# One program for the second MLP, the routing and the experts, in three parts of 20, 32 and 12 batches

## The chip, the cores and the metric

The kernel runs on one core of a Trainium2 chip. The metric is the device time of one execution in microseconds (us); the time of a kernel is the median of its runs.

## The reference, cut to what matters

64 batches of 128 rows with 128 columns (`x`) go through one layer: two attention blocks (self attention, then cross attention to a context of 77 rows with 64 columns), each followed by its own MLP, then a gated residual, then a mixture of experts. All of it is fp32.

```python
x = _ln(xx, ln1_g, ln1_b)
x = x + _mha(x, x, a1_...)            # attention and MLP 1
x = _ln(x, ln2_g, ln2_b)
x = x + _mha(x, ee, a2_...)           # attention and MLP 2; MLP: h = gelu(_ln(x_out) @ li2 + b); x_out + h @ li3 + b
# gated: y = x_in + tanh(g_xattn) * x ; z = _layernorm(y)
# experts: logits = z @ Wg ; the best two of 8 experts per row, weighted by the softmax over these two
# out = y + tanh(g_ffn) * sum over the two of share * (relu(z @ W1[e] + b1[e]) @ W2[e] + b2[e])
```

## The kernel before, in words

The program is a row of blocks, each with its own instruction stream for PE (matrix products), ACT, DVE, POOL and SP (DMA queue); a block begins when all engines have left the one before it. The order within an engine is the order in which the code issues; engines wait for each other on semaphores.

- `prepare`, `attention("a1")`, `mlp("a1")`, `attention("a2")`: not changed in their work.
- `mlp("a2")`: 16 groups of 4 batches. For a group PE transposes the normalised rows (L949), multiplies by li2 (L958), then by li3 (L968); ACT applies the gelu. DVE, per group: the logits of two groups back (L1164), statistics for the group four ahead (L1063), the outcome from PSUM (L1092), the gated residual into `x_next` (L1131), statistics of it (L1101, L1106, L1155), then it waits for POOL's power (L1191, the inverse root, which serves both norms), normalises the group four ahead (L1080) and `yhat` (L1119). ACT keeps `x_next` in `xr` and `yhat` in `xo` (L1039, L1042); PE transposes `yhat` and multiplies by the gate's weights (L979, L986). POOL has only a residual (L1184) and the power per group. Group 9's power starts at 1441.79 us, group 14's at 1487.97.
- `route`: one chain of dependent DVE operations over all 64 batches x 8 experts = 512 columns. It picks the best two experts of each row, counts rows per expert with two matmuls (L1279, L1280), and works out the slot of each row and the expert of each tile, in 4 parts of 16 batches. In a part every expert's rows fill whole tiles of 128 rows, so a part has 16 x 2 + 8 = 40 tiles.
- `experts`: POOL scatters a part's rows to `x_slots` in HBM by 32 indirect DMAs (one per batch and choice, L1443), all 4 parts in order, with the gathers of part 0 behind the scatter of part 2, and so on. SP loads tiles (L1492) and stores results (L1496). For each of the 160 tiles PE transposes (L1524), multiplies by W1 (L1534) and W2 (L1546); ACT copies and applies the relu (L1570, L1580); DVE copies the expert's weights three tiles ahead (L1609, L1611; the expert's number is loaded into registers for four tiles at once, L1601) and finishes the tile (L1619). PE, ACT, DVE and SP run this in hardware loops of four tiles. When a part's results are stored, POOL gathers them back with 32 indirect DMAs (L1457), DVE combines them into `xr` in two halves of 16 operations (L1640), and POOL stores a half to `out` (L1465).

## Time and profile before

| what | us |
|---|---|
| median of 3 runs (lowest, highest) | 1950.1 (1941.02, 1950.17) |
| the profiled execution, device time | 1948.07 |
| its span, from the first to the last instruction | 1946.3 |
| second MLP | 1333 to 1500 |
| routing and scatter of part 0 | 1500 to 1573.5 |
| 160 expert tiles | 1573.5 to 1889 |
| gathers, combine and store of the last part | 1889 to 1946.3 |

All rows further down are of this one execution. PE is the matrix engine, DVE the VectorE, ACT the ScalarE, POOL the GpSimd engine, SP the queue that issues DMAs. Busy time of an engine says nothing by itself: what a stage is worth is read from what the engines wait for in it.

### The profile page before, as it was taken

How to read it: one execution, taken by the hardware profiler on the slowest of the kernel's cores; microseconds unless marked ns; L12 is line 12 of the kernel's file. 1: busy time of each engine (PE TensorE's matmuls, PEld its weight loads, DVE VectorE, ACT ScalarE, POOL GpSimd, SP SyncE). 2: the span in 40 equal slices, each digit the busy share in tenths (PEclk: the TensorE clock that was granted, in tenths of full speed). 3: DMA queues.
4: the chain of work that ended last, by engine and by line, in shares of the span. 5: the costliest groups of instructions: out<-in, count | busy, mean ns of one | idle time of the engine just before them, and what ended most of it. 6: DMA issues, size and time to landing. Idle time of an engine off the chain costs nothing. (4 is left out here: it accounts for less than half of the span.)

```text
span 1946.3 us, 49934 instructions
## 1 busy us (share of the span) xinstructions
PE 1662.0 (85%) x16568; PEld 1245.2 (64%) x16568; DVE 1380.8 (71%) x4098; ACT 1190.7 (61%) x5399; POOL 1148.4 (59%) x1195
## 2 busy tenths in 40 slices
PE   3599999999997897799999999997996069999970
PEld 2256666666666665366767666765775069999970
DVE  1389999999886676388888888875776435676651
ACT  0288887878875442287778787763553047666650
POOL 3588888888754466466565656532221477775526
PEclk9799999999999899599999999988998579999995
DMA  3000000025000000000000000003000033434332
GB/s 87 17 7 13 7 12 8 8 86 144 2 2 2 1 2 1 7 6 4 5 4 5 5 4 4 2 2 115 28 28 17 28 94 117 119 112 125 103 85 81
DMA packets 111275, 72.88 MB, mean 37 GB/s; under 512 B 18208, under 2 KB 104224, under 8 KB 111072
## 3 DMA queue, kind: packets, MB, share of 16 engines
q1 hardware_dynamic: 97552, 46.92, 8.4%
q0 software_dynamic: 9824, 21.78, 3.9%
q8 instruction: 114, 1.87, 0.4%
q10 hardware_dynamic: 3696, 1.58, 0.4%
q14 instruction: 89, 0.73, 0.1%
HBM read 36.68 MB, written 33.55 MB: 36 GB/s over the span
## 5 line engine op out<-in xcount | busy, mean ns | idle before, releaser
L543 ACT ACTIVATE a_e<-a_ps_s,a_nmax 128x128 f32<-128x128 f32 (+1 forms) x2048 | 674.3, 372 | 204.3 <-DVE a_nmax L649 203.9
L829 POOL TENSOR_TENSOR a_e<-a_e,a_rden 128x512 f32<-128x512 f32 (+1 forms) x512 | 443.1, 869 | 334.9 <-DVE a_rden L666 331.6
L543 ACT ACTIVATION_READ_ACCUMULATOR a_e<-a_ps_s,a_nmax 128x1 f32 x2048 | 476.8, 233 | 0.0
L416 PE MATMUL a_ps_t<-ident,a_e 128*128 128x128 f32 (+1 forms) x2048 | 328.1, 286 | 46.3 <-POOL a_e L829 45.9
L416 PEld LDWEIGHTS a_ps_t<-ident,a_e 128*128 128x128 f32 (+1 forms) x2048 | 235.1, 146 | 197.6 <-POOL a_e L829 115.6
L649 DVE TENSOR_REDUCE a_nmax<-a_ps_s 128x4 f32<-128x512 f32 (+1 forms) x512 | 283.6, 575 | 22.5 <-PE a_ps_s L402 21.9
L1580 ACT ACTIVATE moe_h<-moe_ps_h,moe_w 128x128 f32<-128x128 f32 x640 | 182.5, 368 | 101.0 <-PE moe_ps_h L1534 100.4
L662 DVE COPY a_eT<-a_ps_t 77x512 f32<-77x512 f32 x256 | 174.4, 681 | 52.5 <-PE a_ps_t L416 48.2
L658 DVE TENSOR_TENSOR a_eT<-a_ps_t,later 128x512 f32<-128x512 f32 x256 | 175.8, 687 | 50.2 <-PE a_ps_t L416 46.4
L1457 POOL DMA_INDIRECT moe_back<-y_slots,slot x128 | 124.2, 970 | 103.6 <-DVE xr L1640 63.9
L1534 PE MATMUL moe_ps_h<-moe_xT,moe_w 128*128 128x128 f32 x1280 | 171.3, 277 | 6.2 <-ACT moe_xT L1570 4.8
L1443 POOL DMA_INDIRECT x_slots<-xo,slot x128 | 131.0, 1024 | 73.4 <-issue 38.1
L1546 PE MATMUL moe_ps_y<-moe_w,moe_h 128*128 128x128 f32 x1280 | 169.9, 276 | 0.3 <-ACT moe_h L1580 0.3
L1534 PEld LDWEIGHTS moe_ps_h<-moe_xT,moe_w 128*128 128x128 f32 x1280 | 157.1, 193 | 7.4 <-ACT moe_xT L1570 5.8
L402 PEld LDWEIGHTS a_ps_s<-a_k,a_q 32*128 32x128 f32 x4096 | 131.6, 193 | 43.2 <-ACT a_q L529 21.7
L1546 PEld LDWEIGHTS moe_ps_y<-moe_w,moe_h 128*128 128x128 f32 x1280 | 156.6, 193 | 0.5 <-ACT moe_h L1580 0.5
L402 PE MATMUL a_ps_s<-a_k,a_q 32*128 32x128 f32 (+1 forms) x4096 | 153.5, 288 | 2.0 <-ACT a_k L533 1.6
L438 PE MATMUL a_ps_o<-a_eT,a_v 128*32 128x128 f32 (+1 forms) x4096 | 139.3, 277 | 0.0
L376 PE MATMUL a_ps_p<-a_zT,a_wq 128*128 128x512 f32 x242 | 131.9, 628 | 0.8 <-ACT a_zT L520 0.8
L1609 DVE COPY moe_w<-w 128x516 f32 x160 | 70.9, 443 | 81.9 <-issue 64.0
L451 PE MATMUL a_ps_p<-a_li,a_oT 128*128 128x128 f32 x960 | 128.9, 278 | 0.0
L451 PEld LDWEIGHTS a_ps_p<-a_li,a_oT 128*128 128x128 f32 x960 | 118.6, 194 | 0.4 <-issue 0.4
(216 smaller groups left out, 2820.3 us busy)
## 6 DMA issues: line engine op xcount, KB each, us to landing
x_slots<-zeros SPq DMA_DIRECT2D x4, 2560.0 KB, 20.7
moe_x<-x_slots SPq DMA_DIRECT2D x160, 64.0 KB
y_slots<-moe_y SPq DMA_DIRECT2D x160, 64.0 KB
a_xin<-in_x SPq DMA_DIRECT2D x16, 256.0 KB, 2.8
a2m_xin<-in_x SPq DMA_DIRECT2D x16, 256.0 KB, 2.9
out<-xr POOLq DMA_DIRECT2D x8, 512.0 KB, 4.7
w<-in_W SPq DMA_DIRECT2D x1, 2048.0 KB, 8.5
w<-in_W SPq DMA_DIRECT2D x8, 256.0 KB, 4.4
```

The costliest lines, as they stand in the source:

```text
L402: last = nc.tensor.matmul(ps_s[j][:, bcols(b, WIDE)], q[g % 2][head_rows(j), c, bcols(b)], k[g % 2][head_rows(j), at:at + WIDE], start=Tru ...
L416: last = nc.tensor.transpose(ps_t[j % 2][0:keys, bcols(b)], e[:, j, b, :], w.ident[:, :])
L438: last = nc.tensor.matmul(ps_o[head_rows(j), bcols(b)], v[g % 2][:, b, h * HEAD_D:(h + 1) * HEAD_D], eT[:, h % (2 * HPC), bcols(b)], start ...
L451: last = nc.tensor.matmul(bank[:, bcols(b)], oT[g % 2][:, c, bcols(b)], aw.li1[:, c, :], start=(c == 0), stop=(c == HC - 1))
L543: last = nc.scalar.activation(e[:, j, b, :], ps_s[j][:, b * WIDE:b * WIDE + keys], ACT.Exp, bias=nmax[:, j, b:b + 1], accum_out=den[:, n % ...
L649: nc.vector.tensor_reduce(nmax[:, j, :], s, axis=AX.X, op=ALU.max, negate=True).then_inc(maxed, 1)
L658: nc.vector.tensor_tensor(dst.rearrange("t (b s) -> t b s", s=SEQ), ps_t[j % 2][:, :].rearrange("t (b s) -> t b s", s=SEQ), over_batches(w ...
L662: nc.vector.tensor_copy(dst, ps_t[j % 2][0:keys, :]).then_inc(turned_out, 1)
L829: nc.gpsimd.tensor_tensor(e[:, j, :, :], e[:, j, :, :], by, ALU.mult).then_inc(e_scaled, 1)
L1534: last = nc.tensor.matmul(ps_h[p][:, f * P:(f + 1) * P], w1[k][:, f * P:(f + 1) * P], xT[p][:, :], start=True, stop=True)
L1546: last = nc.tensor.matmul(ps_y[k][:, 0:C], h[p][:, f, :], w2[k][:, f * C:(f + 1) * C], start=(f == 0), stop=(f == FC - 1))
L1580: last = nc.scalar.activation(h[p][:, f, :], ps_h[p][:, f * P:(f + 1) * P], ACT.Relu, bias=w1[k][:, FF + f:FF + f + 1])
```

## The change

`mlp("a2")`, `route` and `experts` become one function, `finale`, one block without a stop between them. The 64 batches form three parts of 20, 32 and 12, with 48, 72 and 32 tiles, 152 in all. `mlp` keeps the first MLP alone; its work doesn't change. The routing is cut into steps (`choose`, `total`, `place_experts`, `place_rows`, `place_tiles`) that DVE does part by part: part 0's behind the MLP groups 6, 7 and 8, part 1's choosing behind group 14 and the rest behind tiles 1 to 11, part 2's behind tiles 14 to 30. POOL scatters part 0 from group 9 on, three batches (six DMAs) a group, behind that group's power; then part 1, then part 2, and then gathers 16 units of 4 batches (8 DMAs each). DVE combines a unit behind the tiles in `COMBINED_AT`, and ACT's queue stores it. The last two groups' gate products stand between the first tiles. The four PSUM banks for a tile's result become three, the buffers of the gathers are those of the MLP's `h`, and all tile loops are unrolled. Memory for the weights of the attention blocks is given back after them.

The diff, cut to the parameters and the order of work on each engine; the bodies of the MLP's and the tiles' steps (`turn`, `li2`, `first_product`, `copy_weights` and so on) are those of before with the group or tile number as a constant:

```diff
-PARTS = 4
-PB = BATCH // PARTS
-PART_TILES = PB * SEQ * CHOICES // P + EXPERTS
+PART_GROUPS = [5, 8, 3]
+PARTS = len(PART_GROUPS)
+NB = [n * BG for n in PART_GROUPS]
+BATCH0 = [sum(NB[:a]) for a in range(PARTS)]
+MAX_NB = max(NB)
+TILES = [nb * SEQ * CHOICES // P + EXPERTS for nb in NB]
 TILE0 = 1
+COUNTED_IN = [(BATCH0[a] + NB[a]) // BG + 2 for a in range(PARTS - 1)] + [None]
+COUNT_BEHIND = 18
+UNITS = 4
+COMBINED_AT = ([62 + 5 * u for u in range(NB[0] // 4)] + [131 + 4 * u for u in range(5)]
+               + [sum(TILES)] * (NB[1] // 4 - 5 + NB[2] // 4))
...
-def mlp(nc, d, w, name, r=None):
+def mlp(nc, w):
...
+def finale(nc, d, w, out):
...
+        banks = [ctx.enter_context(nc.psum_tensor(f"f_bank{i}", [P, 512], F32)) for i in range(8)]
+        ps_z, ps_h, ps_y, ps_g = banks[0], banks[1:5], banks[5:7], banks[7]
+        ps_x, ps_he, ps_ye = banks[0:2], banks[2:4], banks[4:7]
...
+        def back(unit, n):
+            i = unit % 4
+            return grouped(h[i // 2][:, 2 * (i % 2) + n, :])
+        units = [(a, b) for a in range(PARTS) for b in range(BATCH0[a], BATCH0[a] + NB[a], 4)]
...
+            def load(i):
+                a, tile = part_of(i)
+                if tile == 0:
+                    sp.wait_ge(scattered[a], CHOICES * NB[a] * 16)
+                if i > 3:
+                    sp.wait_ge(turned, i - 3)
+                sp.dma_start(x_tile[i % 4][:, :],
+                             d["x_slots"][a][tile * P:(tile + 1) * P, :]).then_inc(tile_loaded[i % 4], 16)
+            def store(i):
+                a, tile = part_of(i)
+                sp.wait_ge(e_done, i + 1)
+                sp.dma_start(d["y_slots"][a][tile * P:(tile + 1) * P, :],
+                             y_tile[i % 4][:, :]).then_inc(y_stored[i % 4], 16)
+            for i in range(4):
+                load(i)
+            for quad in range(0, T, 4):
+                if quad + 4 < T:
+                    for k in range(4):
+                        load(quad + 4 + k)
+                for k in range(4):
+                    store(quad + k)
...
+                done = sum(COUNTED_IN[a] is not None and COUNTED_IN[a] <= g + 1 for a in range(PARTS))
+                if done:
+                    pe.wait_ge(counts_out, done)
...
+            def count(a, logits_before):
+                n = NB[a] * E
+                pe.wait_ge(chosen_done, a + 1)
+                pe.wait_ge(logits_out, logits_before)
+                flat = chosen[:, 0:NB[a], :].rearrange("p b e -> p (b e)")
+                nc.tensor.matmul(ps_g[:, 0:n], w.earlier[:, :], flat, start=True, stop=True)
+                nc.tensor.matmul(ps_g[:, n:2 * n], w.ones[:, :], flat, start=True, stop=True).then_inc(counted, 1)
+            turn(0)
+            turn(1)
+            li2(0)
+            for g in range(G):
+                if g + 2 < G:
+                    turn(g + 2)
+                if g > 1:
+                    gate_logits(g - 2)
+                if g + 1 < G:
+                    li2(g + 1)
+                li3(g)
+                for a in range(PARTS):
+                    if COUNTED_IN[a] == g:
+                        count(a, g - 1)
+                if g > 0:
+                    turn_gate(g - 1)
...
+            turn_x(0)
+            turn_x(1)
+            first_product(0)
+            for i in range(T):
+                if i + 2 < T:
+                    turn_x(i + 2)
+                if i + 1 < T:
+                    first_product(i + 1)
+                second_product(i)
+                if i == 1:
+                    gate_logits(G - 2)
+                if i == 3:
+                    turn_gate(G - 1)
+                if i == LAST_LOGITS - 1:
+                    gate_logits(G - 1)
+                if i == COUNT_BEHIND:
+                    count(PARTS - 1, G)
...
+            def take_counts(a):
+                n = NB[a] * E
+                act.wait_ge(counted, a + 1)
+                if a > 0:
+                    act.wait_ge(routed, a)
+                nc.scalar.activation(counts[:, :, 0:n], ps_g[:, 0:2 * n].rearrange("p (o n) -> p o n", n=n),
+                                     ACT.Copy).then_inc(counts_out, 1)
...
+            for g in range(G):
+                if g + 2 < G:
+                    take_z(g + 2)
+                if g + 1 < G:
+                    gelus(g + 1)
+                for a in range(PARTS):
+                    if COUNTED_IN[a] == g:
+                        take_counts(a)
+                if g > 0:
+                    keep(g - 1)
...
+            def store(unit):
+                _, b = units[unit]
+                act.wait_ge(summed, 2 * unit + 2)
+                part = w.xr[:, b * C:(b + 4) * C].rearrange("t (b c) -> t b c", c=C)
+                act.dma_start(out[b:b + 4].rearrange("b t c -> t b c"), part).then_inc(out_stored, 16)
...
+            for i in range(T):
+                if i + 2 < T:
+                    take_x(i + 2)
+                if i + 1 < T:
+                    relus(i + 1)
+                if i == 2:
+                    keep(G - 1)
+                if i == COUNT_BEHIND + 1:
+                    take_counts(PARTS - 1)
+                    act.wait_ge(diff_done, PARTS)
+                    nc.scalar.activation(ediff[:, :], diff[:, :], ACT.Exp).then_inc(ediff_done, 1)
+                if i > 1:
+                    for unit in units_behind(i - 2):
+                        store(unit)
...
+            def choose(a, n):
+                nb = NB[a]
+                rows = slice(BATCH0[a], BATCH0[a] + nb)
+                def flat(t):
+                    return t.rearrange("p b e -> p (b e)")
+                def per_expert(t):
+                    return t[:, 0:nb].unsqueeze(2).to_broadcast([P, nb, E])
+                if n == 0:
+                    dve.wait_ge(logits_out, BATCH0[a] // BG + nb // BG)
+                    if a > 0:
+                        dve.wait_ge(counted, a)
+                then(nc.vector.tensor_reduce(top[n][:, 0:nb], logit[:, rows, :], axis=AX.X, op=ALU.max))
+                then(nc.vector.tensor_tensor(work[0][:, 0:nb, :], logit[:, rows, :], per_expert(top[n]),
+                                             ALU.is_equal))
+                then(nc.vector.scalar_tensor_tensor(flat(work[1][:, 0:nb, :]), flat(work[0][:, 0:nb, :]), -float(E),
+                                                    flat(w.expert_no[:, 0:nb, :]), ALU.mult, ALU.add))
+                then(nc.vector.tensor_reduce(lowest[:, 0:nb], work[1][:, 0:nb, :], axis=AX.X, op=ALU.min))
+                then(nc.vector.tensor_tensor(hot[n][:, 0:nb, :], work[1][:, 0:nb, :], per_expert(lowest),
+                                             ALU.is_equal))
+                if n == 0:
+                    then(nc.vector.scalar_tensor_tensor(flat(logit[:, rows, :]), flat(hot[0][:, 0:nb, :]), -BIG,
+                                                        flat(logit[:, rows, :]), ALU.mult, ALU.add))
+                else:
+                    nc.vector.tensor_tensor(diff[:, rows], top[1][:, 0:nb], top[0][:, 0:nb],
+                                            ALU.subtract).then_inc(diff_done, 1)
+                    nc.vector.tensor_tensor(chosen[:, 0:nb, :], hot[0][:, 0:nb, :], hot[1][:, 0:nb, :],
+                                            ALU.add).then_inc(chosen_done, 1)
...
+            def total(a):
+                nb = NB[a]
+                dve.wait_ge(counts_out, a + 1)
+                then(nc.vector.tensor_copy(upto[0][:, 0:nb, :].rearrange("p b e -> p (b e)"),
+                                           counts[:, 1, 0:nb * E]))
+                now, shift = 0, 1
+                while shift < nb:
+                    x, x_next_ = upto[now], upto[1 - now]
+                    nc.vector.tensor_copy(x_next_[:, 0:shift, :], x[:, 0:shift, :])
+                    then(nc.vector.tensor_tensor(x_next_[:, shift:nb, :], x[:, shift:nb, :], x[:, 0:nb - shift, :],
+                                                 ALU.add))
+                    now, shift = 1 - now, 2 * shift
...
+            def place_rows(a):
+                nb = NB[a]
+                rows = slice(BATCH0[a], BATCH0[a] + nb)
+                s = slot[:, 0:nb, :].rearrange("p b e -> p (b e)")
+                totals = upto[totals_in(a)][:, 0:nb, :].rearrange("p b e -> p (b e)")
+                then(nc.vector.tensor_tensor(s, counts[:, 0, 0:nb * E], totals, ALU.add))
+                then(nc.vector.tensor_tensor(s, counts[:, 1, 0:nb * E], s, ALU.subtract))
+                first = first_slot[:, :].unsqueeze(1).to_broadcast([P, nb, E])
+                then(nc.vector.tensor_tensor(slot[:, 0:nb, :], first, slot[:, 0:nb, :], ALU.subtract))
+                for n in range(2):
+                    then(nc.vector.tensor_tensor(work[n][:, 0:nb, :], slot[:, 0:nb, :], hot[n][:, 0:nb, :], ALU.mult))
+                    then(nc.vector.tensor_reduce(top[n][:, 0:nb], work[n][:, 0:nb, :], axis=AX.X, op=ALU.add))
+                    last = nc.vector.tensor_copy(slot_no[n][:, rows], top[n][:, 0:nb])
+                last.then_inc(routed, 1)
...
+            for g in range(G):
+                group(g)
+                for a in range(PARTS - 1):
+                    if g == COUNTED_IN[a] - 1:
+                        choose(a, 0)
+                        choose(a, 1)
+                if g == COUNTED_IN[0]:
+                    total(0)
+                    place_experts(0)
+                if g == COUNTED_IN[0] + 1:
+                    place_rows(0)
+                    place_tiles(0)
+                if g == G - 2:
+                    dve.wait_ge(experts_loaded, 16 * (3 + E))
+                    for i, expert in enumerate(experts_of(0, 3)):
+                        copy_weights(i, expert)
...
+                if i % 4 == 0:
+                    chosen_experts = experts_of(i + 3, min(4, T - i - 3))
+                if i + 3 < T:
+                    copy_weights(i + 3, chosen_experts[i % 4])
+                finish(i)
+                if i == 1:
+                    total(1)
+                if i == 2:
+                    take_logits(G - 2)
+                if i == 4:
+                    place_experts(1)
+                if i == LAST_LOGITS:
+                    take_logits(G - 1)
+                    place_rows(1)
+                if i == 11:
+                    place_tiles(1)
+                if i == 14:
+                    choose(2, 0)
+                if i == COUNT_BEHIND - 1:
+                    choose(2, 1)
+                if i == COUNT_BEHIND + 3:
+                    total(2)
+                if i == COUNT_BEHIND + 6:
+                    place_experts(2)
+                if i == COUNT_BEHIND + 9:
+                    place_rows(2)
+                if i == COUNT_BEHIND + 12:
+                    place_tiles(2)
+                if i == COUNT_BEHIND + 15:
+                    make_shares()
+                if i == COUNT_BEHIND + 16:
+                    dve.wait_ge(x_kept, G)
+                for unit in units_behind(i):
+                    combine(unit)
+            for unit in units_behind(T):
+                combine(unit)
...
+            def scatter(a, first, last):
+                if first == 0:
+                    pool.wait_ge(w.slots_cleared, 16 * PARTS)
+                    pool.wait_ge(routed, a + 1)
+                    pool.wait_ge(z_kept, (BATCH0[a] + NB[a]) // BG)
+                for b in range(BATCH0[a] + first, BATCH0[a] + last):
                     for n in range(2):
+                        slots = bass.IndirectOffsetOnAxis(ap=slot_no[n][:, b:b + 1], axis=0)
                         nc.gpsimd.indirect_dma_start(d["x_slots"][a][:, :], slots, w.xo[:, b * C:(b + 1) * C],
                                                      None).then_inc(scattered[a], 16)
+            def gather(unit):
+                a, b0 = units[unit]
                 for k in range(4):
+                    pool.wait_ge(y_stored[k], 16 * sum(TILES[:a + 1]) // 4)
+                if unit >= UNITS:
+                    pool.wait_ge(summed, 2 * (unit - UNITS) + 2)
+                for j in range(4):
                     for n in range(2):
+                        slots = bass.IndirectOffsetOnAxis(ap=slot_no[n][:, b0 + j:b0 + j + 1], axis=0)
+                        nc.gpsimd.indirect_dma_start(back(unit, n)[:, j, :], None, d["y_slots"][a][:, :],
+                                                     slots).then_inc(gathered[unit % UNITS], 16)
+            residual(0)
+            for n in range(LEAD):
+                power(n + 1, 0, BG)
+            begin = COUNTED_IN[0] + 2
+            for g in range(G):
+                if g + 1 < G:
+                    residual(g + 1)
+                power(g + LEAD + 1, 0 if g + LEAD < G else BG, 2 * BG)
+                if g >= begin:
+                    scatter(0, min((g - begin) * 3, NB[0]), min((g - begin + 1) * 3, NB[0]))
+            scatter(0, (G - begin) * 3, NB[0])
+            for a in range(1, PARTS):
+                scatter(a, 0, NB[a])
+            for unit in range(len(units)):
+                gather(unit)
```

## Rows read from the trace of the kernel before

**Rows 1.** Windows: busy us and instructions per engine, PE clock, DMA share, GB/s.
```profile
1500.00:1573.50 73.50, 3.78 (x4) 1.17 (x4) 27.20 (x58) 1.54 (x2) 33.58 (x35) 0.50 0.09 32
1573.50:1889.00 315.50, 308.55 (x2720) 306.51 (x2720) 197.91 (x553) 211.62 (x800) 195.32 (x194) 0.99 0.39 112
```

**Rows 2.** Chain that ended last: start us, duration us, what; before tiles and at end.
```profile
1569.30 2.21 DMA x_slots<-xo,slot
...
1573.53 0.85 PE moe_ps_x L1524 x2
...
1891.33 1.01 POOL moe_back L1457
...
1930.30 2.61 DMA moe_back<-y_slots,slot
1932.93 2.20 DVE xr L1640 x8
```

**Rows 3.** Timeline, a steady MLP group: start, duration us, what, [idle before <-releaser].
```profile
1429.22 0.69 DVE L1092 TENSOR_TENSOR a2m_y<-a2m_ps_y,xr 128x512 f32<-128x512 f32 x1 [0.36 <-DVE a2m_st L1063]
...
1430.11 0.72 DVE L1131 SCALAR_TENSOR_TENSOR a2m_x_next<-a2m_y,tanh,a2m_xin 128x512 f32<-128x512 f32 x1
...
1432.51 1.65 POOL L1191 TENSOR_TENSOR a2m_rstd<-a2m_veps,minus_half 128x8 f32<-128x8 f32 x1 [6.40 <-DVE a2m_veps L1155]
...
1434.12 1.27 POOL L1184 TENSOR_TENSOR xr<-xr,xo 128x512 f32<-128x512 f32 x1
1434.19 2.05 DVE L1080 TENSOR_SCALAR a2m_z<-xo,a2m_mv,a2m_rstd 128x128 f32<-128x128 f32 x4 [1.76 <-POOL a2m_rstd L1191]
```

**Rows 4.** Timeline of groups 9 and 14 of the MLP: power, and the last normalisation.
```profile
1441.79 1.65 POOL L1191 TENSOR_TENSOR a2m_rstd<-a2m_veps,minus_half 128x8 f32<-128x8 f32 x1 [6.40 <-DVE a2m_veps L1155]
...
1487.97 1.02 POOL L1191 TENSOR_TENSOR a2m_rstd<-a2m_veps,minus_half 128x4 f32<-128x4 f32 x1 [7.03 <-DVE a2m_veps L1155]
1489.02 1.12 DVE L1119 TENSOR_SCALAR a2m_yhat<-a2m_x_next,a2m_mv,a2m_rstd 128x128 f32<-128x128 f32 x4 [1.13 <-POOL a2m_rstd L1191]
```

**Rows 5.** Timeline of the routing on DVE, and its first weight copy.
```profile
1513.10 0.69 DVE L1326 COPY route_upto<-route_ps_count 128x512 f32<-128x512 f32 x1 [2.63 <-PE route_ps_count L1280]
...
1516.30 0.42 DVE L1331 TENSOR_TENSOR route_upto<-route_upto 128x256 f32<-128x256 f32 x1
1516.75 0.69 DVE L1340 TENSOR_TENSOR route_upto<-route_upto,multiples 128x512 f32<-128x512 f32 x1
...
1530.82 0.43 DVE L1609 COPY moe_w<-w 128x516 f32 x1 [2.57 <-issue]
```

**Rows 6.** The page's costliest groups: count, busy us, mean ns, idle ahead, releaser.
```profile
L1457 POOL DMA_INDIRECT moe_back<-y_slots,slot x128 | 124.2, 970 | 103.6 <-DVE xr L1640 63.9
...
L1443 POOL DMA_INDIRECT x_slots<-xo,slot x128 | 131.0, 1024 | 73.4 <-issue 38.1
```

**Rows 7.** The scatter's line alone: ns least/median/most, first and last start us.
```profile
L1443 POOL DMA_INDIRECT x_slots<-xo,slot x128: 954/958/1498, 1529.6 to 1740.5; - x128
```

**Rows 8.** Timeline of the tiles: first finish, DVE copies, two turns of PE.
```profile
1580.01 0.29 DVE L1619 TENSOR_TENSOR moe_y<-moe_ps_y,moe_w 128x128 f32<-128x128 f32 x1 [46.06 <-PE moe_ps_y L1546]
...
1602.88 0.43 DVE L1609 COPY moe_w<-w 128x516 f32 x1 [1.72 <-issue]
...
1604.06 0.43 DVE L1609 COPY moe_w<-w 128x516 f32 x1
...
1738.40 0.27 PE L1524 MATMUL moe_ps_x<-ident,moe_x 128*128 128x128 f32 x1
...
1740.29 0.27 PE L1524 MATMUL moe_ps_x<-ident,moe_x 128*128 128x128 f32 x1
```

**Rows 9.** Timeline around a combine on DVE beside the tiles.
```profile
1707.30 4.43 DVE L1640 SCALAR_TENSOR_TENSOR xr<-moe_back,share,xr 128x128 f32<-128x128 f32 x16
...
1712.17 1.13 PE L1534 MATMUL moe_ps_h<-moe_xT,moe_w 128*128 128x128 f32 x8 [1.21 <-ACT moe_xT L1570]
```

**Rows 10.** Timeline: the last tile's finish.
```profile
1888.60 0.29 DVE L1619 TENSOR_TENSOR moe_y<-moe_ps_y,moe_w 128x128 f32<-128x128 f32 x1 [1.20 <-PE moe_ps_y L1546]
```

More of the change, by code:

```diff
@@ L992, in body @@
                     turn(g + 2, p)
-                if not first and (not isinstance(g, int) or g >= 2):
-                    gate_logits(g - 2, p)
                 if exists(g + 1):
@@ L997, in body @@
                 li3(g, p)
-                if not first and (not isinstance(g, int) or g >= 1):
-                    turn_gate(g - 1, 1 - p)
             turn(0, 0)
@@ new lines, in finale @@
+        xin = [sb(f"xin{i}", [P, BG, C]) for i in range(2)]
+        x_next = sb("x_next", [P, BG, C])
+        gateT = [sb(f"gateT{i}", [C, TOK]) for i in range(2)]
+        top = [sb(f"top{i}", [P, MAX_NB]) for i in range(2)]
+        work = [sb(f"work{i}", [P, MAX_NB, E]) for i in range(2)]
+        lowest = sb("lowest", [P, MAX_NB])
+        hot = [sb(f"hot{i}", [P, MAX_NB, E]) for i in range(2)]
+        chosen = sb("chosen", [P, MAX_NB, E])
+        counts = sb("counts", [P, 2, MAX_NB * E])
@@ new lines, in second_product @@
+            def second_product(i):
+                pe.wait_ge(relu, i + 1)
+                pe.wait_ge(w2_copied, i + 1)
+                if i > 2:
+                    pe.wait_ge(e_done, i - 2)
+                elif i > 0:
+                    pe.wait_ge(y_done, G)
+                for f in range(FC):
+                    last = nc.tensor.matmul(ps_ye[i % 3][:, 0:C], he[i % 2][:, f, :], w2[i % 4][:, f * C:(f + 1) * C],
+                                            start=(f == 0), stop=(f == FC - 1))
+                last.then_inc(e_down, 1)
@@ L1287, in _, with stats3, aggr3 @@
+            for tile in (T - 2, T - 1, T):
+                for unit in units_behind(tile):
+                    store(unit)
+            act.wait_ge(out_stored, 16 * len(units))
         @block.vector
         def _(dve):
+            def stats3(g):
+                for b in range(BG):
+                    last = nc.vector.bn_stats(st[:, b, :], w.xo[:, batch_cols(g, b)])
+                last.then_inc(stats, 1)
+            def aggr3():
+                for b in range(BG):
+                    last = nc.vector.bn_aggr(mv[:, b, :], st[:, b, :])
+                last.then_inc(aggr, 1)
@@ new lines, in finish, with combine @@
+            def finish(i):
+                k = i % 4
+                dve.wait_ge(e_down, i + 1)
+                if i > 3:
+                    dve.wait_ge(y_stored[k], rounds(i - 4))
+                nc.vector.tensor_tensor(y_tile[k][:, :], ps_ye[i % 3][:, 0:C], w2[k][:, FF:FF + C],
+                                        ALU.add).then_inc(e_done, 1)
+            def combine(unit):
+                _, b0 = units[unit]
+                dve.wait_ge(gathered[unit % UNITS], (unit // UNITS + 1) * CHOICES * 4 * 16)
+                for n in range(2):
+                    if n:
+                        dve.wait_ge(summed, 2 * unit + 1)
+                    for j in range(4):
+                        x = w.xr[:, (b0 + j) * C:(b0 + j + 1) * C]
+                        last = nc.vector.scalar_tensor_tensor(x, back(unit, n)[:, j, :],
+                                                              share[n][:, b0 + j:b0 + j + 1], x, ALU.mult, ALU.add)
+                    last.then_inc(summed, 1)
```

838 lines of the change are left out of this document (378 added, 460 removed).

## The prediction

> **What bounds the kernel now.** I read the windows first, cut where the stages change. Between the last product of the second MLP and the first expert tile lie 73.5 us in which PE is busy for 3.8 and sits at the 0.50 clock (1.2 GHz); in the 315.5 us of tiles after it PE is busy for 308.6 [rows 1]. The chain of waits says what the gap is: it reaches the first tile from the last of 32 scatters of part 0, each issued singly by POOL, and behind the last tile it runs along gathers of part 3, again singly, from 1891.3 to 1930.3 [rows 2]. So the end is PE's pace in the tiles, plus a routing and scatter ahead of them and 32 gathers, a combine and a store behind. Third, the timeline of one steady group of the MLP: PE sets a period of 9.28 us (1432.51 to 1441.79), but DVE is nearly as full: it idles 0.36 us ahead of its outcome and 1.76 us waiting for POOL's power [rows 3, 4]. POOL has the room there, DVE does not.
>
> **What is the same.** The attention, the first MLP and the loads of expert weights keep their work and order; the three iotas are smaller; the zero fill has 152 tiles instead of 160. All cost nothing: they are ahead of or beside the attention. Unrolling the tile loops removes loop registers and branches. Two turns of PE are 1.89 us apart inside the old loops [rows 8], so I take 0; a gain is bounded by the rows too, since 160 tiles of 1.89 are 302 of the 315 us.
>
> **Part 0's routing inside the MLP.** It is 47 DVE operations over 160 columns or fewer. Widths of 256 and 512 took 0.42 and 0.69 us, the next starting 0.03 later [rows 5]; a line through them gives 0.35 for a dependent operation of 160 and 0.2 for the smallest. The choosing is 4.4 us, the totals 2.4, the experts' places 2.3, the rows 2.8, the tiles 1.4: 13.3 us, put behind groups 6, 7 and 8. DVE's 0.36 us a group hides little, and PE's transposition of the gate waits for the same DVE work. I take 13 us on the path; the bounds are 0 (hidden) and 26 (if these operations meet POOL's as the normalisation did: 2.05 us beside POOL's residual against 1.12 for four such operations without it [rows 3, 4]). The count of part 0 on PE and its copy on ACT lie inside DVE's 4.4.
>
> **Part 0's scatter inside the MLP.** From group 9 POOL issues six scatters a group beside a residual (1.27) and a power (1.65, later 1.02) [rows 3, 4]. A scatter costs 0.96 alone, 1.02 in the mean, 1.50 at worst, and 0.30 between two (38.1 over the gaps of 128) [rows 6, 7]: a pitch between 1.26 and 1.80, and I take 1.30 here, as DVE copies less than beside the tiles. Six are 7.8; with the rest 10.8 a group, more than the 9.28. Now POOL is the bound and DVE waits for its power: three periods of 10.8 and two of 10.2 from group 9 to group 14, 52.8 us where it took 46.2 (1441.79 to 1487.97) [rows 4]. So the normalised group 14, finished at 1490.1 before (1489.02 + 1.12), now ends at 1490.1 + 13 + 6.6 = 1509.7.
>
> **From there to the first tile.** DVE then chooses for part 1 (13 operations of 256, 0.45 each: 5.6), loads three expert numbers (2.57 us of idle [rows 5]) and copies three pairs of weights (0.75 each: 2.3, from the copies in [rows 8]) before group 15: 1520.2. What is queued behind that is all of group 15. Its residual into x_next waits for ACT's copy of group 14, which stands behind the copy of part 1's counts, which waits for PE's counts, which wait for DVE's logits: counts 2.0 (DVE waited 2.63 for double width [rows 5]; bounds 1.3 and 2.6), two ACT copies 1.3, and with 0.4 of signals 1523.9. Then 2.4 to the power (1430.11 to 1432.51), power 1.0, and the last four scatters: the last starts at 1531.1. From the start of the last scatter to the first turn took 4.23 (1569.30 to 1573.53) [rows 2]. First turn **1535.3** against 1573.5: 38.2 us gained.
>
> **The tiles of part 0.** E is that first turn. DVE's first finish comes 6.5 behind it (1580.01 [rows 8]) and its next at E + 8.4. It then does part 1's totals (3.0), places (2.5) and rows (3.5) between tiles 1 and 7, with six tiles at 1.18 (1602.88 to 1604.06 [rows 8]), one load of registers (1.7) and about 2 of waiting for PE's late gate products: part 1 is routed at E + 27.8. Only then POOL starts its 64 scatters, at 1.33 (1.02 + 0.30, [rows 6]): the last starts at E + 27.9 + 83.8, and tile 48 turns 4.2 later, **E + 115.9**. PE alone would be there at E + 6.5 + 45 x 1.89 + about 10 for the rest of the routing on DVE, E + 102: it waits some 14 us. SP waits there too, with four y stores queued behind the load; these are not needed before.
>
> **The combines.** POOL goes on with 24 scatters until E + 144.9, then gathers, at 0.97 + 0.30 = 1.27 each [rows 6, 7]. Eight are a unit: the first has landed at E + 144.9 + 7 x 1.27 + 2.6 = E + 156.4 (landing: 1930.30 to 1932.93 [rows 2]), the fifth at E + 197.0. Combine 0 stands behind tile 62, reached at E + 115.9 + 6.5 + 26.5 = E + 149, so DVE waits 7 us for it, with the copies of weights for tile 66 on, and ACT with its store, queued behind. From there five tiles of PE (9.5) are shorter than a unit (10.2), so DVE stays tied to the gathers until the fifth combine (half of 4.43: 2.2) ends at E + 199.2. DVE may lag 2.9 before PE notices: a combine of 4.43, which put off the next copy by some 4.1, cost PE 1.21 [rows 9]. So tile 119 finishes at E + 199.2 - 2.9 + 37 x 1.89 = E + 266.2.
>
> **The tail.** The gathers of part 1 start 2.7 later (1888.60 to 1891.33) [rows 2, 10], E + 268.9, and 11 units, 88 gathers, follow one another: 87 x 1.27 = 110.5, against only 32 tiles, about 67 us with the five combines in them. The work left on POOL behind the last tile is longer than the 32 gathers of now, though the last part is smaller. Landing 2.6, combine 2.2, and 9.0 to the end (1932.93 + 4.41 to 1946.3): E + 393.2. The sum is 1535.3 + 393.2 = 1928.5, against 1946.3: **17.8 us less**, 38.2 gained ahead of the tiles, 15 from eight tiles fewer, and 35 given back as waits at tile 48, at tile 62 and in the longer gathers. The profiled execution took 1948.1, the median of the runs is 2.0 above; taken off the median, 17.8 gives **1932 us**.
>
> **Rivals.** (1) POOL and DVE hide in the MLP what I charge there. For it speaks that DVE waited 1.76 us a group for power, and that with scatters in place of the residual its normalisation runs at 1.12. Then E is up to 20 us earlier and everything follows: 1912. Against it: the 0.36 us. (2) The give-back is larger: the routing operations are slowed beside POOL as the normalisation was, 13 us more: 1945, and no difference that can be told. (3) **Slower**, by POOL's pitch beside DVE's copies. About 250 issues are on the path (34 in the MLP, 88 scatters and 128 gathers, a few of the gathers covered). Each 0.1 us on the pitch is 25 us. Below +0.11 it stays within 0.5% of before, above it is slower; at 1.45, a quarter of the way to the worst row, it is 1962, and with the worst row's 1.80 on all of them about 2045. Against it: 1.02 is the mean of just such issues, most of them beside copies. The Trainium skill, "SBUF — State Buffer", sections "SBUF: two separate sides" and "Who interferes with whom", speaks against this change: a copy of fp32 from SBUF to SBUF on VectorE holds the port pair that GpSimd needs for writing descriptors, and its example has a transfer of 620 ns take 3100 beside one. By that factor of five, for the 0.8 of 1.9 us that DVE copies per tile, the 250 issues would cost some 400 us more; the rows show 1.02 against 0.96, so here it does not agree. (4) That the routed part comes in time, with no wait at tile 48, is excluded by 64 x 1.26 = 81 us from E + 28.
>
> **How the numbers follow.** Forecast (1924 to 1942) 0.47; rival 1, 0.18; rival 2, 0.2; rival 3, 0.15. The terms with bounds: routing 0 to 26, part 0's scatter pitch 1.26 to 1.80, counts 1.3 to 2.6. The range goes from rival 1 to a pitch 0.09 above mine: 1912 to 1955; some 0.05 lie below it and 0.15 above. About 0.5% is what a measurement of this kernel can tell from no change: 1940.3 to 1959.9. Faster: rival 1 and nearly all of the forecast, 0.60; within: the rest of the forecast and rival 2, 0.25; slower: rival 3, 0.15.
>
> **What would show it.** The first turn of an expert tile near 1535, with POOL's powers 10 to 11 us apart in groups 10 to 14; the next part's first turn waiting for scatters near E + 116; DVE idle ahead of the combine of the first unit; 88 gathers without a gap up to the end, the first of them near E + 269. It is wrong if the scatters in the MLP leave the powers 9.3 apart, if their pitch beside the tiles is above 1.4, or if the chain ends anywhere but on POOL's gathers.

## The result and the profile after

The changed kernel takes 1929.57 us (median of 12 runs, 1924.15 to 1940.91) against 1949.8 for the kernel before (12 runs): a ratio of 0.9913, 95% interval 0.9894 to 0.9932. The profiled execution took 1924.95 us, its span 1923.2. Between one profile and the next the stages ahead of the change move as a whole: GpSimd's power for group 0 of the second MLP starts anywhere from 1351.4 to 1361.1 us in the ten experiments below. So traces are compared from that power (1357.38 before, 1356.66 after) or from E, the start of PE's first transposition (a turn) of an expert tile. One stretch differs even between traces of the same code: from E to the last gather it is 382.2 us here, and 386.7, 386.4 and 383.8 in experiments 8 to 10, which change only the last store. They lose these 1.7 to 4.6 us mostly between tiles 48 and 119, and why stays open; a difference of that size between two traces shows nothing there.

| stretch (us) | before | after |
|---|---|---|
| power of group 0 to E (1573.53 before, 1533.46 after) | 216.2 | 176.8 |
| E to the start of the last gather (1930.30, 1915.61) | 356.8 | 382.2 |
| from there to the end of the span (1946.3, 1923.2) | 16.0 | 7.6 |

39 us are gained ahead of the tiles, 25 given back in and behind them though there are eight tiles fewer, and 8 gained at the very end.

Timeline of after, the powers of groups 6, 9, 10, 11 and 14 (answers to [rows 4]):

```profile
1411.52 1.65 POOL L1831 TENSOR_TENSOR f_rstd<-f_veps,minus_half 128x8 f32<-128x8 f32 x1 [6.40 <-DVE f_veps L1606]
...
1451.50 1.65 POOL L1831 TENSOR_TENSOR f_rstd<-f_veps,minus_half 128x8 f32<-128x8 f32 x1 [10.11 <-DVE f_veps L1606]
1464.57 1.67 POOL L1831 TENSOR_TENSOR f_rstd<-f_veps,minus_half 128x8 f32<-128x8 f32 x1 [2.46 <-DVE f_veps L1606]
1475.51 1.67 POOL L1831 TENSOR_TENSOR f_rstd<-f_veps,minus_half 128x8 f32<-128x8 f32 x1
...
1506.32 1.04 POOL L1831 TENSOR_TENSOR f_rstd<-f_veps,minus_half 128x4 f32<-128x4 f32 x1
```

Up to group 10 POOL waits for DVE, which routes part 0 behind groups 6 to 8; from group 11 to group 14 it waits for nothing, its own scatters fill the period. In steady groups before it waited 6.40 us.

The chain of waits of after (start, duration, what; answers to [rows 2]):

```profile
1529.35 0.96 POOL x_slots L1843
1530.31 30.30 issue
1560.61 0.96 POOL x_slots L1843
...
1644.10 2.22 DMA x_slots<-xo,f_slot_no
...
1646.33 1.89 DMA f_x<-x_slots
...
1648.26 0.48 PE f_bank L1383
...
1686.12 4.67 issue
1690.79 2.05 PE f_bank L1392 x8
...
1915.61 2.51 DMA f_h<-y_slots,f_slot_no
...
1918.14 1.15 DVE xr L1756 x4
```

After part 0's last scatter POOL has nothing routed for 30.3 us; then 64 scatters end with the one at 1644.10, and tile 48 turns behind its landing. At 1686.12 PE runs out of weights, since DVE waits in the first combine for a gather and its copies of weights stand behind it. After the last gather of part 0 POOL waits again, 74.5 us, until tile 119 is stored; 88 gathers follow, and the end hangs on the last of them:

```profile
1804.58 1.06 POOL L1855 DMA_INDIRECT f_h<-y_slots,f_slot_no  x1 [74.52 <-DMA y_slots<-f_y]
```

The two waits and what follows them, in the timeline, and windows around the second (busy us and instructions of PE, PEld, DVE, ACT, POOL; granted clock; DMA share; GB/s):

```profile
1648.26 0.48 PE L1383 MATMUL f_bank<-ident,f_x 128*128 128x128 f32 x1 [11.94 <-DMA f_x<-x_slots]
...
1688.00 2.35 DVE L1756 SCALAR_TENSOR_TENSOR xr<-f_h,f_share,xr 128x128 f32<-128x128 f32 x8 [5.45 <-DMA f_h<-y_slots,f_slot_no]
...
1690.79 2.05 PE L1392 MATMUL f_bank<-f_xT,f_w 128*128 128x128 f32 x8 [4.67 <-issue]
1692.63 1.92 PE L1404 MATMUL f_bank<-f_w,f_he 128*128 128x128 f32 x8
1694.34 0.42 PE L1383 MATMUL f_bank<-ident,f_x 128*128 128x128 f32 x1
1694.55 1.68 PE L1392 MATMUL f_bank<-f_xT,f_w 128*128 128x128 f32 x8
1696.07 1.06 PE L1404 MATMUL f_bank<-f_w,f_he 128*128 128x128 f32 x8
```

```profile
1680.00:1686.00 6.00, 6.00 (x55) 5.88 (x54) 1.91 (x6) 4.24 (x18) 4.48 (x6) 1.00 0.36 97
1686.00:1692.00 6.00, 1.33 (x8) 1.24 (x7) 3.82 (x13) 0.58 (x3) 4.77 (x5) 0.75 0.28 79
1692.00:1698.00 6.00, 6.00 (x39) 6.00 (x39) 3.45 (x10) 2.73 (x10) 4.49 (x5) 0.68 0.53 145
```

This wait of PE costs more than its length: behind the 4.67 us three packets of eight products take 2.05, 1.92 and 1.68 us instead of 1.06, at the lower clock (1.2 GHz; granted 0.50 from 1690.8 to 1694.4 us, 1.00 from 1696 on); that is 2.5 us on top.

### The profile page after: what moved, and what is told of

Same layout as the page of the kernel before. It is cut to its first block and busy times, and to the rows that moved or that the text cites. A ratio compares the mean times of both kernels' runs of the same rounds, so it can differ in the third digit from the quotient of the medians.

```text
span 1923.2 us, 47934 instructions
## 1 busy us (share of the span) xinstructions
PE 1660.6 (86%) x16440; PEld 1240.5 (64%) x16440; DVE 1377.6 (72%) x4167; ACT 1182.7 (61%) x5362; POOL 1142.0 (59%) x1187
## 5 line engine op out<-in xcount | busy, mean ns | idle before, releaser
L1488 ACT ACTIVATE f_he<-f_bank,f_w 128x128 f32<-128x128 f32 x608 | 173.9, 369 | 97.7 <-PE f_bank L1392 97.7
L1855 POOL DMA_INDIRECT f_h<-y_slots,f_slot_no x128 | 127.0, 992 | 113.2 <-DMA y_slots<-f_y 75.7
L1392 PE MATMUL f_bank<-f_xT,f_w 128*128 128x128 f32 x1216 | 166.3, 281 | 12.7 <-issue 10.2
L1843 POOL DMA_INDIRECT x_slots<-xo,f_slot_no x128 | 130.1, 1016 | 68.3 <-issue 68.0
L1404 PE MATMUL f_bank<-f_w,f_he 128*128 128x128 f32 x1216 | 163.6, 278 | 0.3 <-ACT f_he L1488 0.3
L1392 PEld LDWEIGHTS f_bank<-f_xT,f_w 128*128 128x128 f32 x1216 | 152.6, 197 | 14.6 <-issue 11.2
L1404 PEld LDWEIGHTS f_bank<-f_w,f_he 128*128 128x128 f32 x1216 | 150.8, 195 | 0.7 <-ACT f_he L1488 0.5
L452 PEld LDWEIGHTS a_ps_o<-a_eT,a_v 128*32 128x32 f32 (+1 forms) x4096 | 104.8, 110 | 16.1 <-issue 1.8
```

Of the source, the lines that this page charges most:

```text
L452: last = nc.tensor.matmul(ps_o[head_rows(j), bcols(b)], v[g % 2][:, b, h * HEAD_D:(h + 1) * HEAD_D], eT[:, h % (2 * HPC), bcols(b)], start ...
L1392: last = nc.tensor.matmul(ps_he[p][:, f * P:(f + 1) * P], w1[i % 4][:, f * P:(f + 1) * P], xT[p][:, :], start=True, stop=True)
L1404: last = nc.tensor.matmul(ps_ye[i % 3][:, 0:C], he[i % 2][:, f, :], w2[i % 4][:, f * C:(f + 1) * C], start=(f == 0), stop=(f == FC - 1))
L1843: nc.gpsimd.indirect_dma_start(d["x_slots"][a][:, :], slots, w.xo[:, b * C:(b + 1) * C], None).then_inc(scattered[a], 16)
L1855: nc.gpsimd.indirect_dma_start(back(unit, n)[:, j, :], None, d["y_slots"][a][:, :], slots).then_inc(gathered[unit % UNITS], 16)
```

## Experiments

My theory T: from E on, the end is set by POOL's serial issues, in the order 64 + 24 scatters, 40 gathers, 88 gathers, with PE's tiles between; rivals: PE or DVE set the pace; or the scatters only move their cost into the MLP. Each run is timed beside the kernel before on the same chip; ratios are to that, to be held against 0.9913.

**1. Part 0's scatters behind the MLP**

```diff
-            begin = COUNTED_IN[0] + 2
+            begin = G
```

> All 40 scatters of part 0 are issued behind the second MLP instead of 36 of them between its groups. Theory (from the first expert tile on, the end is set by GpSimd's serial issues; a scatter in the MLP lengthens it by less than its own 1.29 us): the powers of groups 9 to 14 come 9.3 us apart again instead of 10.8 or so, which brings the last power from 1524.1 to about 1514, then 40 scatters take 40 x 1.29 = 51.6 us, and the first tile turns near 1570 instead of 1533.5. All later distances from that turn stay, so the time rises by about 36 us, to 1961 to 1966. Rival (the scatters cost the MLP as much as they save behind it, since GpSimd issues the same number either way): the first turn moves by under 12 us and the time stays within 10 us of the changed kernel.

Measured: 1973.59 us, ratio 1.0124 (1.0082 to 1.0165): without this one placement the change is a loss. That is more than I expected (1961 to 1966): E comes 217.7 us behind the power of group 0 instead of 176.8, 40.9 later and not 36, as group 15's power comes only 4.5 us sooner and not 10. From E tile 48 turns at E + 115.1 (114.8), and the last gather starts at E + 386.3 (382.2), 4 us that lie within what traces of the same code differ by. The powers split what routing and scatters cost the MLP:

```profile
1415.60 1.65 POOL L1831 TENSOR_TENSOR f_rstd<-f_veps,minus_half 128x8 f32<-128x8 f32 x1 [6.41 <-DVE f_veps L1606]
...
1469.02 1.65 POOL L1831 TENSOR_TENSOR f_rstd<-f_veps,minus_half 128x8 f32<-128x8 f32 x1 [9.95 <-DVE f_veps L1606]
...
1505.90 1.02 POOL L1831 TENSOR_TENSOR f_rstd<-f_veps,minus_half 128x4 f32<-128x4 f32 x1 [7.03 <-DVE f_veps L1606]
```

Groups 6 to 10 take 53.4 us here too, where four periods of 9.28 are 37.1: 16.3 us is the price of part 0's routing alone. Its operations stand behind groups 6 to 8 and take 12.7 us in this trace, yet group 10 is late too, by 3.5. PE's timeline says why:

```profile
1452.19 1.09 PE L1339 MATMUL f_bank<-ident,f_yhat 128*128 128x128 f32 x4 [3.51 <-issue]
...
1455.70 6.37 PE L1317 MATMUL f_bank<-f_zT,a_li 128*128 128x512 f32 x8
...
1467.67 3.68 PE L1317 MATMUL f_bank<-f_zT,a_li 128*128 128x512 f32 x8
```

Behind a wait of 3.51 us the products by li2 take 6.37 us instead of 3.68, at the lower clock (granted 0.50 from 1452 to 1459 us, 1.00 from 1462 on). Groups 10 to 14 take 36.9 us against 41.8 with the scatters in them: 36 scatters cost the MLP 4.9 us and save 36 x 1.27 = 46 behind it. The rival falls.

**2. Gathers of part 0 ahead of part 2's scatters**

```diff
-            for a in range(1, PARTS):
-                scatter(a, 0, NB[a])
-            for unit in range(len(units)):
+            scatter(1, 0, NB[1])
+            for unit in range(NB[0] // 4):
+                gather(unit)
+            scatter(2, 0, NB[2])
+            for unit in range(NB[0] // 4, len(units)):
                 gather(unit)
```

> GpSimd gathers the five units of part 0 ahead of the 24 scatters of part 2 instead of behind them. Theory: the wait of the first combine for its gather (VectorE 5.45 us, TensorE 4.67 us in the changed kernel) goes, the wait at tile 48 (11.9 us) stays, since the scatters of part 1 still come first; the time falls by 4.7 to 5.5 us, to about 1924 against a median of 1929.6. Rival (VectorE and TensorE set the pace of the tiles, GpSimd has slack): no change. A larger gain than 8 us would speak for a wait that I have not seen.

Measured: 1918.9 us, ratio 0.9842 (0.98 to 0.9884). The median fell by 10.7 us, twice what I expected, though the four runs spread from 1913.5 to 1923.9. In the trace the wait of the first combine is gone while that at tile 48 stays (13.01 us), and the last gather starts at E + 375.9, 6.2 us sooner than in the changed kernel: the stall of 4.67 and the 2.5 behind it, less the 1.1 by which the wait at tile 48 is longer. (To the end of the span it is 5.4, 384.3 against 389.7.) So the stall is worth what its rows say; as traces of the same code differ by up to 4.6 us there, what the larger difference of the medians is stays open. One more wait showed itself:

```profile
1649.49 0.95 POOL L1843 DMA_INDIRECT x_slots<-xo,f_slot_no  x1 [0.30 <-issue]
1662.85 1.11 POOL L1855 DMA_INDIRECT f_h<-y_slots,f_slot_no  x1 [12.40 <-DMA y_slots<-f_y]
```

The stores of tiles 44 to 47 stand in SP's queue behind the load of tile 48, which waits for the scatters: the gathers could not start before that. In the changed kernel part 2's scatters cover it.

**3. Route part 1 before the first tile**

```diff
+            total(1)
+            place_experts(1)
+            place_rows(1)
             for i in range(T):
...
-                if i == 1:
-                    total(1)
...
-                if i == 4:
-                    place_experts(1)
                 if i == LAST_LOGITS:
                     take_logits(G - 1)
-                    place_rows(1)
```

> The three routing steps of part 1 on VectorE (totals 2.9 us, places of the experts 2.3 us, places of the rows 3.6 us) stand right behind the MLP's last normalization, in the 11.9 us in which VectorE waits for the first tile's product, instead of behind tiles 1, 4 and 7. Theory: the scatters of part 1 start near 1537 instead of 1560.6 and end near 1621; tile 48 (which TensorE reaches 103 us behind the first turn) no longer waits (11.9 us less), the first combine doesn't either (4.7 us less), and as all that follows hangs on the finish of tile 119 the end comes 16.6 us sooner: about 1913 against 1929.6, ratio to before about 0.981. Rival 1 (the tiles are set by VectorE's weight copies or by TensorE): both waits turn into others and the time moves by under 3 us. Rival 2 (the early routing pushes the first tile's finish out): the first turn stays, but tile 0 to 3 come later by up to 9 us and eat the gain.

Measured: 1904.77 us, ratio 0.9774 (0.9732 to 0.9817), more than T expected.

```profile
1538.16 1.04 PE L1383 MATMUL f_bank<-ident,f_x 128*128 128x128 f32 x2 [11.24 <-DMA f_x<-x_slots]
```

```profile
1540.52 0.96 POOL L1841 DMA_INDIRECT x_slots<-xo,f_slot_no  x1 [5.44 <-issue]
```

Part 1's scatters start at E + 2.4 instead of E + 27.2, and from E on no wait of PE over 3 us is left. The first gather of part 1 comes at E + 244.5 instead of E + 271.1. The turn of tile 48 divides the 26.6 us:

```profile
1637.45 0.27 PE L1383 MATMUL f_bank<-ident,f_x 128*128 128x128 f32 x1
```

This is E + 99.3, against E + 114.8. These 15.5 us are the wait of 11.9 and the routing that no longer stands between tiles. The tiles from 48 to 119 make the other 11.1: 1.6 up to tile 62, in products at 1.2 GHz behind the wait; 6.1 from there to tile 70, in the 4.67 at the first combine and the products behind it; 3.4 between tiles 80 and 100, in short waits beside the fourth and fifth combine. I had counted the two waits alone. Tile 0's finish stayed at E + 5.9 (6.1). Rivals 1 and 2 fall.

**4. A small delay ahead of each scatter of part 1**

```diff
+                        if a == 1:
+                            nc.gpsimd.memset(pad[:, 2 * (b - BATCH0[a]) + n, :], 0.0)
```

> A small memset (128x32, own columns of a pad, estimated at 0.2 us between the 0.17 us of 128x8 and the 0.27 us of 128x128) stands ahead of each of the 64 scatters of part 1; it computes nothing that is used. Theory (GpSimd's issues set tile 48): the 64 scatters take 64 x 0.2 = 13 us longer (up to 64 x 0.5 = 32 us if each memset brings the 0.30 us gap of its own), tile 48 turns later by the same, and so does the end: 1942 to 1962, and in the profile the end moves by as much as the last scatter of part 1 does. Rival (the wait at tile 48 is a transfer or routing wait): the end moves by under half of what the last scatter moves.

Measured: 1929.46 us, ratio 0.9902 (0.9867 to 0.9936). The dose was missed: the 64 scatters took 85.0 us instead of 83.5 (83.5 to 84.6 in experiments 2, 3 and 8 to 10, without it), as the memset lies in the 0.30 us that pass between two of them anyway. Nothing follows for T.

```profile
1570.35 0.96 POOL L1846 DMA_INDIRECT x_slots<-xo,f_slot_no  x1 [0.17 <-issue]
1571.30 0.15 POOL L1845 MEMSET f_pad<- 128x32 f32 x1
1571.61 0.96 POOL L1846 DMA_INDIRECT x_slots<-xo,f_slot_no  x1 [0.17 <-issue]
```

**5. The same with a longer operation, ahead of every fourth**

```diff
+                        if a == 1 and n == 0 and b % 2 == 0:
+                            k = 4 * (b - BATCH0[a])
+                            nc.gpsimd.tensor_tensor(pad[:, k:k + 4], w.ones[:, 0:4], w.minus_half[:, 0:4], ALU.pow)
```

> A power of a 128x4 tile (1.04 us in the MLP) into own columns of a pad stands ahead of every fourth of the 64 scatters of part 1, 16 in all; it computes nothing that is used. Theory (GpSimd's issues set tile 48 and the first combine): the last scatter of part 1 comes 16 x 1.04 to 16 x 1.34 = 17 to 21 us later, and the turn of tile 48, the first combine and the end with it: 1946 to 1951 against 1929.6. Rival (the tiles have slack against the scatters): the end moves by less than half of what the last scatter moves.

Measured: 1944.42 us, ratio 0.9991 (0.9969 to 1.0014).

```profile
1669.87 0.47 PE L1384 MATMUL f_bank<-ident,f_x 128*128 128x128 f32 x1 [28.75 <-DMA f_x<-x_slots]
...
1712.40 2.05 PE L1393 MATMUL f_bank<-f_xT,f_w 128*128 128x128 f32 x8 [4.67 <-issue]
```

Counted from E, the last scatter of part 1 moved by 17.0 us, the turn of tile 48 by 16.9, the first combine by 16.9, the last gather by 16.8 and the end of the span by 16.7: about one for one, through 104 tiles and 128 gathers. The time rose by less: the median lies under the 1946 to 1951 that I expected, and by the ratios the kernel is 15 us slower than the changed one. That fits the trace within the 4.6 us by which traces of the same code differ; a slack of two or three us is not excluded by it. T holds, and the rival (less than half) falls.

**6. Parts of 20, 28 and 16 batches**

```diff
-PART_GROUPS = [5, 8, 3]
+PART_GROUPS = [5, 7, 4]
-COMBINED_AT = ([62 + 5 * u for u in range(NB[0] // 4)] + [131 + 4 * u for u in range(5)]
+COMBINED_AT = ([62 + 5 * u for u in range(NB[0] // 4)] + [123 + 5 * u for u in range(5)]
```

> Parts of 20, 28 and 16 batches instead of 20, 32 and 12. Theory (the end is set by the 88 gathers behind the last tile of part 1): that tile is the 112th instead of the 120th, so the first of the 88 gathers starts 8 tiles or 15 us sooner, at 256 us from the first turn instead of 271; but the 32 gathers of part 2 may not start before its last tile, near 334 us, and take 32 x 1.276 = 40.8 us, so the last one starts near 375 instead of 382: 7 us less, 1922 against 1929.6. The wait at tile 48 shrinks from 12 to 1 us (8 x 2 scatters x 0.66 fewer ahead of it), and the stall at the first combine grows by the same, since 88 scatters still stand ahead of the first gather. Rival (the number of issues on GpSimd alone decides): the number is the same and so is the time, within 2 us.

Measured: 1914.42 us, ratio 0.9853 (0.9822 to 0.9884), where I expected 1922. The first of the 88 gathers starts at E + 255.0, the 32 last ones at E + 332.3, the last at E + 371.1: 11 us sooner, where I expected 7, as these 32 start 1.7 us sooner and take 31 steps of 1.253 us. The stall at the first combine grew to 15.98 us, by about what the wait at tile 48 lost (1.64 instead of 11.94). Another 5 us were gained ahead of E (171.8 behind the power of group 0): part 1 is chosen behind group 13 here instead of 14. So the number of issues isn't all, but where the chain of gathers may begin.

**7. Early routing and these parts together**

> The early routing of part 1 together with the parts of 20, 28 and 16 batches. Theory: without waits ahead of it the 112th tile ends about 15 us before the 120th did with the early routing alone (244.5 us from the first turn), the last tile near 305, so the 32 last gathers run from 306 to 347 where the last one started at 355.9: 9 us less than the early routing alone, about 1896 against 1904.8. Rival (the gain of the two is the same wait, counted twice): no better than the early routing alone.

Measured: 1888.47 us, ratio 0.971 (0.9671 to 0.9748), the best version. Against the changed kernel the ratio falls by 0.0203, that of the two alone by 0.0139 and 0.0060: the gains add. I expected 1896, 9 us less than the early routing alone. In the trace it is 6.4 from E to the end (357.0 against 363.4), and 4.8 more ahead of E, which I had left out.

**8 to 10. The end of the span.** The largest miss of my sum lies behind the last combine. Three kernels change the last store alone: its queue, its size (the last two units at once), and both.

```diff
+            _, b = units[-1]
+            pool.wait_ge(summed, 2 * len(units))
...
+            pool.dma_start(out[b:b + 4].rearrange("b t c -> t b c"), part).then_inc(last_stored, 16)
```

> The last unit's store (256 KB) is issued on GpSimd's queue, as before the change, instead of ScalarE's; everything else stays. In the kernel before, the span ended 9.0 us behind the last combine (512 KB, GpSimd's queue), in the changed one 2.75 us behind it (256 KB, ScalarE's queue). If the queue makes the difference, the span ends 8 to 9 us behind the last combine here; if the size does, 3 to 4 us.

```profile
1919.76 2.31 DVE L1758 SCALAR_TENSOR_TENSOR xr<-f_h,f_share,xr 128x128 f32<-128x128 f32 x8 [7.62 <-DMA f_h<-y_slots,f_slot_no]
1922.37 0.82 POOL L1878 DMA_DIRECT2D out<-xr  x1 [4.14 <-DVE xr L1758]
```

```diff
+            _, b = units[-2]
+            act.wait_ge(summed, 2 * len(units))
...
+            act.dma_start(out[b:b + 8].rearrange("b t c -> t b c"), part).then_inc(out_stored, 16)
```

> The last two units are stored together (512 KB) by ScalarE's queue, behind the last combine. The span ended 2.75 us behind the last combine in the changed kernel (256 KB, ScalarE's queue) and 6.2 us with the same 256 KB on GpSimd's queue; 8.96 us in the kernel before (512 KB, GpSimd's queue). If the size makes the other part of the difference, 5 to 6 us here; if it doesn't, 3 to 4 us.

> The last two units stored together (512 KB) on GpSimd's queue, as in the kernel before in size and queue. If queue and size are all of it, the span ends 8.5 to 9.5 us behind the last combine; if the size doesn't matter, near the 6.2 us that the 256 KB took there.

```profile
1923.92 2.31 DVE L1758 SCALAR_TENSOR_TENSOR xr<-f_h,f_share,xr 128x128 f32<-128x128 f32 x8 [7.64 <-DMA f_h<-y_slots,f_slot_no]
1926.53 0.96 POOL L1878 DMA_DIRECT2D out<-xr  x1 [4.21 <-DVE xr L1758]
```

The changed kernel, then experiment 2, whose last store is the same:

```profile
1918.14 2.31 DVE L1756 SCALAR_TENSOR_TENSOR xr<-f_h,f_share,xr 128x128 f32<-128x128 f32 x8 [7.67 <-DMA f_h<-y_slots,f_slot_no]
1920.48 0.38 ACTq L1496 DMA_DIRECT2D out<-xr  x1
```

```profile
1916.20 2.32 DVE L1756 SCALAR_TENSOR_TENSOR xr<-f_h,f_share,xr 128x128 f32<-128x128 f32 x8 [7.85 <-DMA f_h<-y_slots,f_slot_no]
1918.55 0.38 ACTq L1496 DMA_DIRECT2D out<-xr  x1
```

From the end of the last combine to the end of the span (1923.2, 1922.1; 1928.3, 1925.3 and 1933.6 in the three): 2.75 us in the changed kernel, 6.2 with 256 KB on POOL's queue, 3.6 with 512 KB on ACT's, 7.4 with 512 KB on POOL's. (I had expected 8 to 9 or 3 to 4 for the first of the three, and near 6.2 or 8.5 to 9.5 for the last; both lie between.) Experiments 1 and 3 to 7 have 2.75 too, but experiment 2 has 3.6 with the changed kernel's own 256 KB on ACT's queue. So the queue makes 2.6 to 3.7 us, of which 0.7 is its issue (POOL begins 0.30 us behind the combine and takes 0.82, ACT 0.03 and 0.38). That the size makes any difference isn't shown: 0.9 on ACT's queue is what the same store differs by from trace to trace. Of the 9.0 before, 1.6 stay open. (One run each: 1930.03, 1927.07 and 1935.33 us.)

## Why the prediction held, and where its steps were off

Forecast 1932 us, measured 1929.57; a span of 1928.5 predicted, 1923.2 profiled. The mechanism was right, several terms were not. That the time came within 2.4 us is in part luck: the last store was priced 6.2 too long, the tiles up to 119 about 2 too short (up to 6.7 in the traces of experiments 8 to 10), and the profiled execution lies 4.6 us under its median where that of the kernel before lay 2.0 under its own.

- **First turn**, predicted 1535.3, was 1533.46. Part 0's routing cost 16.3 us, not 13: I priced DVE's operations and not that PE comes out of a wait of 3.51 us for them at 1.2 GHz. Its scatters cost 4.9, not 6.6. The two errors almost cancel: groups 6 to 14 take 94.8 us, 93.6 in the sum. From the normalised group 14 to E it was 24.8 instead of 25.6, group 0 came 0.7 sooner, and groups 0 to 6 took 1.7 less, which no step had forecast.
- **Part 1's wait** held: routed at E + 27.2 (27.8), scatters at 1.325 (1.33), tile 48 at E + 114.8 (115.9), PE waiting 11.9 (14).
- **The combines**, the step "DVE may lag 2.9 before PE notices" gave 1.0 too much: DVE waited 5.45 us instead of 7, and tile 119's finish began 68.0 us behind the end of the fifth combine, where 67.0 were in the sum. That combine itself ended at E + 200.4 instead of E + 199.2: the gathers began 1.7 sooner, but beside the tiles they came 1.34 us apart, not 1.27, which is 2.6 over 39. The first gather of part 1 stands at E + 271.1 instead of E + 268.9.
- **The tail** of 88 gathers took 111.0 us (110.5), with no gap.
- **"9.0 to the end" failed**: I carried over the distance of the kernel before, though the diff gives the store to ACT's queue. It was 2.75. This 6.2 is more than the whole 5.3 by which the span was missed.
- **Rival 1** (the routing hides in the MLP) fell with the 16.3 us, **rival 2** (another 13 us for operations slowed beside POOL) with the 12.7 us that DVE's operations took in experiment 1, against 13.3 in the sum.
- **Rival 3** (POOL's pitch beside DVE's copies) fell by the page and the scatter's line:

```profile
L1855 POOL DMA_INDIRECT f_h<-y_slots,f_slot_no x128 | 127.0, 992 | 113.2 <-DMA y_slots<-f_y 75.7
...
L1843 POOL DMA_INDIRECT x_slots<-xo,f_slot_no x128 | 130.1, 1016 | 68.3 <-issue 68.0
```

```profile
L1843 POOL DMA_INDIRECT x_slots<-xo,f_slot_no x40: 954/958/1139, 1524.9 to 1574.3; - x40
```

The second fence is experiment 1 (ns least/median/most), 40 scatters, all but the first two while DVE has nothing to do: a pitch of 1.268 us. For part 1's 64 beside the tiles, with the copies, the median is the same 958 ns, the longest 1271 and the pitch 1.325: copies cost 0.06 us an issue. (Among the 40 gathers beside the tiles the longest took 1573 ns.) Of the 16 scatters over 1.05 us 14 began while DVE copied weights, of the other 48 only 5. The Trainium skill, "SBUF — State Buffer", section "A bandwidth-pool intuition that's wrong (but worth ruling out)", has such a transfer wait until the copy ends; these 14 of 16, lengthened by no more than 0.3 us beside copies of 0.43 and 0.49, go with that; the factor of five of its example was not met here.
- **"Excluded" rival 4** (the routed part comes in time) was excluded for this order of work only: experiment 3 shows that it does once the routing stands in DVE's idle 11.9 us ahead of the first finish. I had that idle time in my own sum, and didn't ask what else could stand in it.

## What to carry to other kernels

When one engine issues transfers singly, write its issues down as one list from the first to the last and look for the stretches in which it has nothing to issue (30.3 and 74.5 us here): what makes these wait is the next thing to move, and a delay of 17.0 us in the first of them moved the end by 16.7. Work that only has to be started early (scatters) belongs into an earlier stage in which its engine idles, even where it stretches that stage: 4.9 us bought 46. And a distance taken over from the old kernel is good only while the queue of the transfer in it stays.

## What the runs showed of the hardware

- Two waits of TensorE had a second price: 2.5 us behind 4.67, 2.7 behind 3.51 in the products by li2 alone, paid in products at the lower clock (granted 0.50). Behind 1.31 us, at 1723.3 in the changed kernel, the granted clock stayed 1.00.
- The same 256 KB store ended 2.6 to 3.5 us later from GpSimd's queue (6.2 us behind the last combine, one trace) than from ScalarE's (2.75 in seven traces, 3.6 in one). The Trainium skill, "DMA: Bandwidth & Descriptors", section "Specifications", gives about 1 us and 0.6 us to the first byte for the two; the difference here, up to the end of the span, is several times that.
- An operation of 0.15 us between two indirect DMAs of GpSimd adds at most 0.02 us (1.5 us over 64), one of 1.04 us adds 1.06 (17.0 over 16): the 0.30 us between two issues can be used by a short operation.
